# Two token tiles of gathered rows summed between the first up products, and the shared down weights loaded during the expert steps

**Profiler page.** How to read it: one execution, slowest core, us unless ns; L and a number is a source line. 1 busy time by engine, 2 the same in 40 slices (tenths; PEclk the granted TensorE clock), 3 DMA queues, 4 the chain that set the end, 5 groups by cost and what they waited for, 6 DMA issues and landing times. The chain is left out here.

```text
span 2142.8 us, 32631 instructions; the slowest of 8 cores (2118.8 to 2142.8 us)
## 1 busy us (share of the span) xinstructions
PE 1824.9 (85%) x9891; PEld 906.4 (42%) x9891; DVE 939.8 (44%) x2125; ACT 721.6 (34%) x1037; POOL 795.4 (37%) x844
## 2 busy tenths in 40 slices
PE   4899999998968636889997999998999999888751
PEld 2444444443535413444443454554445455343220
DVE  5544444443646631223332333333333233268877
ACT  2422222222635512323332333333333333244432
POOL 0010000000446643444443554554545453345652
PEclk9999999999988758999998999999999999999976
DMA  8799999999999368697888879788865966799997
GB/s 209 99 131 129 123 124 122 121 120 135 155 164 196 92 156 238 170 277 196 230 236 217 248 187 237 193 242 222 228 164 151 291 186 181 194 306 312 314 321 260
DMA packets 137383, 421.96 MB, mean 197 GB/s; under 512 B 50273, under 2 KB 50664, under 8 KB 126208
## 3 DMA queue, kind: packets, MB, share of 16 engines
q0 software_dynamic: 98192, 286.79, 67.8%
q1 hardware_dynamic: 39024, 133.10, 17.1%
HBM read 1048.55 MB, written 155.21 MB: 562 GB/s over the span
## 5 line engine op out<-in xcount | busy, mean ns | idle before, releaser
L463 PE MATMUL pj<-xn_fm,wa 128*128 128x512 bf16 x2048 | 450.1, 383 | 7.2 <-ACT xn_fm L507 7.2
L1068 PE MATMUL pu<-big,xT 128*128 128x512 bf16 x1032 | 260.9, 398 | 65.1 <-DMA big<-pc,widx 65.1
L463 PEld LDWEIGHTS pj<-xn_fm,wa 128*128 128x128 bf16 x2048 | 201.9, 99 | 254.2 <-issue 18.0
L1194 DVE TENSOR_TENSOR hd<-sg,pu 128x512 bf16<-128x512 f32 x159 | 109.4, 688 | 389.4 <-PE pu L1068 279.5
L1127 ACT ACTIVATE ys<-pyy 128x512 f32<-128x512 f32 x159 | 94.9, 597 | 496.9 <-PE pyy L1081 421.2
L1081 PE MATMUL pyy<-big,hT 128*128 128x512 bf16 x1032 | 252.0, 388 | 1.3 <-DVE hT L1185 1.2
L1058 PE MATMUL pg<-big,xT 128*128 128x512 bf16 x1032 | 245.5, 381 | 3.7 <-ACT xT L1121 2.5
L984 POOL DMA_INDIRECT xg<-ln,xidx x159 | 160.0, 1006 | 204.2 <-PE pxt L1048 194.3
L579 POOL DMA_INDIRECT big<-wf,widx x129 | 127.7, 990 | 183.8 <-PE pu L1068 128.3
L1247 POOL DMA_INDIRECT big<-y,slot x128 | 147.3, 1151 | 118.3 <-DVE big L1424 81.0
L1153 DVE COPY ys<-pyy 128x512 f32<-128x512 f32 x159 | 110.0, 692 | 182.2 <-PE pyy L1081 157.4
(11 more groups left out here) (221 smaller groups left out, 2106.6 us busy)
## 6 DMA issues: line engine op xcount, KB each, us to landing
y<-ys SPq DMA_DIRECT2D x159, 512.0 KB
pc<-wp POOLq DMA_DIRECT2D x48, 1024.0 KB, 47.7
big<-x SPq DMA_DIRECT2D x32, 512.0 KB, 12.1
wa<-wa POOLq DMA_DIRECT2D x16, 1024.0 KB, 35.4
xc<-x SPq DMA_DIRECT2D x16, 512.0 KB, 22.7
x<-x SPq DMA_DIRECT2D x16, 512.0 KB
out<-big SPq DMA_DIRECT2D x16, 512.0 KB
big<-wout POOLq DMA_DIRECT2D x4, 1024.0 KB, 23.9
```

Of the source, the lines that this page charges most:

```text
L463: last = t.matmul(pj[n % 6][:, :], wa[hc % 3][:, kc, k, :], xn_fm[:, kc, tt * 512:(tt + 1) * 512], start=(kc == 0), stop=(kc == DC - 1))
L1068: last = t.matmul(pu[:, :], xT[k % 2][:, c, :], wb[l][:, 4096 + 512 * c:4608 + 512 * c], start=(c == 0), stop=(c == DC - 1))
```

**Starting point.**

| What | Value |
|---|---|
| Time before, median of 3 (lowest to highest) | 2129.74 us (2128.81 to 2143.31) |
| Profiled execution, its own time | 2144.36 us |
| Profiled execution, span of the slowest core (core 1) | 2142.8 us |
| Spans of the eight cores | 2118.8 to 2142.8 us |
| Granted TensorE clock, mean of the cores | 0.925 to 0.931 |
| TensorE (PE) busy over the span | 1824.9 us (85%) |
| VectorE (DVE) busy over the span | 939.8 us (44%) |
| ScalarE (ACT) busy over the span | 721.6 us (34%) |
| GpSimd (POOL) busy over the span | 795.4 us (37%) |
| DMA moved | 421.96 MB, mean 197 GB/s |

**Task.**

```python
# x: (8, 2048, 1024), one sequence to a core
x = x + _layernorm(_L0_attn_ref(_layernorm(x), ...))       # gated scan layer, its products and a scan
x = x + _layernorm(_L0_ffn_ref(_layernorm(x), ...))        # the layer that the change touches

def _L0_ffn_ref(hidden_states, ...):
    x = hidden_states.reshape(-1, H)                        # H = 1024
    topk_idx, topk_w = _gate(x, gate_w, gate_bias)          # 8 of 32 experts for each token, and their weights
    g = einsum('th,eih->eti', x, expert_gate)               # I = 512
    u = einsum('th,eih->eti', x, expert_up)
    outs = einsum('eti,ehi->eth', silu(g) * u, expert_down)
    gathered = take_along_axis(transpose(outs, (1, 0, 2)), topk_idx[:, :, None], axis=1)
    final = (gathered * topk_w[:, :, None]).sum(1)          # 8 rows to a token
    shared = _mlp(x, shared_gate, shared_up, shared_down)   # 1024 -> 1024 -> 1024
    return final + shared
```

**Change tried.** Eight of the last expert steps take the lists 4, 0, 1, 3, 4, 0, 1, 3, so list 2 has its last step at step 149 (`ENDS`) and not at the end. Its weight buffer is now the tile `over`, whose space also holds the shared down weights `shd` and the turned rows `lnT0` of the first group. The shared down weights are loaded in four DMAs at steps 151 to 154, where there were two at the start of the last stage. The rows of the second group (`lr[0]`) are loaded after step 149's store. In the last stage the first 16 gathered rows, those of token tiles 0 and 1, are summed between the first eight `middle` calls (1, 2, 2, 2, 2, 2, 2, 3 of them), and both tiles add `psd` last. The tiles from 2 on are as before. `down(1)` waits for tile 0's addition, `down(2)` for tile 1's.

```diff
@@ -46,7 +46,8 @@
 
 
     lists = [l for r in range(3, LISTS) for l in range(r)]
-    lists += [k % LISTS for k in range(NST - len(lists))]
+    lists += [k % LISTS for k in range(NST - len(lists) - 8)]
+    lists += [4, 0, 1, 3, 4, 0, 1, 3]
     length = [lists.count(l) for l in range(LISTS)]
     first = [sum(length[:l]) for l in range(LISTS)]
     seen = [0] * LISTS
@@ -59,6 +60,7 @@
 
 
 STEPS, FIRST = visits()
+ENDS = max(t for t, x in enumerate(STEPS) if x[0] == 2)
 NCONST = 13 + len(FIRST) - 1
 
 
@@ -221,7 +223,7 @@
     d_lr = [signal(f"ln_rows_landed{i}") for i in range(2)]
     t_lt = signal("ln_rows_turned")
     s_lt = signal("ln_turned_copied")
-    v_py0 = signal("first_shared_added")
+    v_py = signal("shared_added_last")
     d_x1f = [signal(f"x1_back{i}") for i in range(2)]
     t_sg = signal("sh_gate_product")
     s_sg = signal("sh_silu_made")
@@ -570,7 +572,8 @@
     plg = ps(sC, "plg", [128, NTOK, NE])
     prk = ps(sC, "prk", [128, 512])
 
-    wb = [big[:, l * (NF + NP) * CH:(l + 1) * (NF + NP) * CH] for l in range(LISTS - 1)]
+    quarter = [big[:, q * (NF + NP) * CH:(q + 1) * (NF + NP) * CH] for q in range(4)]
+    wb = quarter[0:2] + [None] + quarter[2:4]
     begin = [[x[0] for x in STEPS].index(l) for l in range(LISTS)]
 
     def gather_gate(g, t, last_weight):
@@ -953,15 +956,19 @@
     sS = ExitStack()
     shg = sb(sS, "shg_sb", [128, DC, DM], BF16)
     shu = sb(sS, "shu_sb", [128, DC, DM], BF16)
-    lnT0 = sb(sS, "lnT0", [128, DC, 512], BF16)
+
+    over = sb(sS, "over", [128, (NF + NP) * CH], BF16)
+    wb[2] = over[:, :]
+    shd = over[:, 0:DC * DM].rearrange("p (c d) -> p c d", d=DM)
+    lnT0 = over[:, DC * DM:DC * (DM + 512)].rearrange("p (c n) -> p c n", n=512)
+    lr = [sb(sS, "lr0", [128, 4, DM], BF16)]
     sE = ExitStack()
-    wb.append(sb(sE, "wb4", [128, (NF + NP) * CH], BF16)[:, :])
+    ys = [sb(sE, f"ys{i}", [128, DM]) for i in range(YR)]
     xg = [sb(sE, f"xg{i}", [128, DM], BF16) for i in range(XR)]
     xT = [sb(sE, f"xT{i}", [128, DC, 128], BF16) for i in range(2)]
     sg = sb(sE, "sg", [128, NI])
     hd = [sb(sE, f"hd{i}", [128, NI], BF16) for i in range(2)]
     hT = [sb(sE, f"hT{i}", [128, 4, 128], BF16) for i in range(2)]
-    ys = [sb(sE, f"ys{i}", [128, DM]) for i in range(YR)]
     k8f = sb(sE, "k8f", [128, 8])
     kd = sb(sE, "kd", [128, NE])
     ws = sb(sE, "ws", [128, NTOK])
@@ -1028,6 +1035,10 @@
                     src, dst = (shg_d, shg) if q < DC else (shu_d, shu)
                     q %= DC
                     d_shw.on(g.dma_start(dst[:, q, :], src[:, q, :]), 16)
+                if ENDS + 2 <= t < ENDS + 6:
+                    q = t - ENDS - 2
+                    g.wait_ge(t_dn.sem, ENDS + 1)
+                    d_shd.on(g.dma_start(shd[:, 2 * q:2 * q + 2, :], shd_d[:, 2 * q:2 * q + 2, :]), 16)
 
         @block.sync
         def _(y):
@@ -1036,6 +1047,10 @@
                 y.wait_ge(v_yh.sem, t + 1)
                 j = STEPS[t][2]
                 d_y[t % YR].on(y.dma_start(y_d[128 * j:128 * j + 128, :], ys[t % YR][:, :]), 16)
+                if t == ENDS:
+                    y.wait_ge(d_ln2.sem, 16 * NTOK)
+                    d_lr[0].on(y.dma_start(lr[0][:, :, :], bass.AP(
+                        ln2_d.tensor, 512 * DM, [[DM, 128], [128 * DM, 4], [1, DM]])), 16)
 
         @block.tensor
         def _(t):
@@ -1114,6 +1129,7 @@
                 s.wait_ge(t_xt.sem, k + 1)
                 if k >= NST:
                     n = 128 * (k - NST)
+                    s.wait_ge(t_dn.sem, ENDS + 1)
                     s_xt.on(s.activation(lnT0[:, :, n:n + 128], pxt[k % 2][:, :, :], AF.Copy))
                     return
                 if k >= 2:
@@ -1215,9 +1231,8 @@
 
 
     sF = ExitStack()
+    mid = [sb(sF, f"mid{i}", [128, DC, 512], BF16) for i in range(2)]
     lnT1 = sb(sF, "lnT1", [128, DC, 512], BF16)
-    shd = sb(sF, "shd_sb", [128, DC, DM], BF16)
-    mid = [sb(sF, f"mid{i}", [128, DC, 512], BF16) for i in range(2)]
     sgl = [sb(sF, f"sgl{i}", [128, 512]) for i in range(2)]
     rows = [big32[:, i * DM:(i + 1) * DM] for i in range(RR)]
     x1f = [big32[:, i * DM:(i + 1) * DM] for i in range(RR, RR + 2)]
@@ -1229,14 +1244,12 @@
     psu = [ps(sF, f"psu{i}", [128, 512]) for i in range(2)]
     psd = ps(sF, "psd", [128, DM])
     plt = [ps(sF, f"plt{i}", [128, 1024], BF16) for i in range(2)]
-    lr = [sb(sF, f"lr{i}", [128, 4, DM], BF16) for i in range(2)]
+    lr.append(sb(sF, "lr1", [128, 4, DM], BF16))
     lnT = [lnT0, lnT1]
 
     with nc.Block(no_gpsimd_drain=True) as block:
         @block.gpsimd
         def _(g):
-            for q in range(2):
-                d_shd.on(g.dma_start(shd[:, 4 * q:4 * q + 4, :], shd_d[:, 4 * q:4 * q + 4, :]), 16)
             for i in range(YR):
                 g.wait_ge(d_y[i].sem, 16 * len(range(i, NST, YR)))
             g.wait_ge(v_w8.sem, 1)
@@ -1253,7 +1266,6 @@
                 d_lr[(grp - 1) % 2].on(y.dma_start(lr[(grp - 1) % 2][:, :, :], bass.AP(
                     ln2_d.tensor, 512 * grp * DM, [[DM, 128], [128 * DM, 4], [1, DM]])), 16)
 
-            ln_rows(1)
             ln_rows(2)
             for i in range(3):
                 y.wait_ge(d_x1[i].sem, 16 * len(range(i, NTOK, 3)))
@@ -1308,9 +1320,9 @@
             def down(i):
                 grp = i // 4
                 t.wait_ge(v_mid.sem, 8 * grp + 8)
-                if i == 1:
-                    t.wait_ge(v_py0.sem, 1)
-                elif i >= 2:
+                if 1 <= i <= 2:
+                    t.wait_ge(v_py.sem, i)
+                elif i > 2:
                     t.wait_ge(v_row.sem, KE * (i - 1) + 1)
                 for c in range(DC):
                     for h in range(2):
@@ -1321,7 +1333,7 @@
             t.wait_ge(d_shw.sem, 16 * 2 * DC)
             for n in range(8):
                 gateup(n)
-            t.wait_ge(d_shd.sem, 32)
+            t.wait_ge(d_shd.sem, 64)
             for i in range(NTOK):
                 down(i)
                 if i == 0:
@@ -1347,9 +1359,9 @@
 
             def square(i):
                 s.wait_ge(v_row.sem, KE * (i + 1))
-                if i == 0:
-                    s.wait_ge(v_py0.sem, 1)
-                else:
+                if i < 2:
+                    s.wait_ge(v_py.sem, i + 1)
+                if i >= 1:
                     s.wait_ge(s_qf.sem, i)
                 s_qf.on(s.activation(fj[:, :], acc[i % 3][:, :], AF.Square, accum_out=fst["sq"][:, i:i + 1]))
 
@@ -1424,19 +1436,22 @@
                     v_row.on(v.scalar_tensor_tensor(acc[i % 3][:, :], rows[n % RR][:, :], w8[:, i, k:k + 1], before,
                                                     ALU.mult, ALU.add, **total))
 
-            def first_sum():
-
-                done = 0
-                for n in range(8):
-                    middle(n)
-                    for _ in range((0, 0, 0, 1, 1, 2, 2, 2)[n]):
-                        row(0, done, acc[0][:, :] if done else None)
-                        done += 1
-                v.wait_ge(t_sd.sem, 1)
-                v.wait_ge(v_row.sem, KE)
-                v_py0.on(v.scalar_tensor_tensor(acc[0][:, :], acc[0][:, :], 1.0, psd[:, :], ALU.mult, ALU.add,
-                                                accum_out=col("sum", 0)))
-                v.wait_ge(v_py0.sem, 1)
+            def shared(i):
+
+                v.wait_ge(t_sd.sem, i + 1)
+                v.wait_ge(v_row.sem, KE * (i + 1))
+                v_py.on(v.scalar_tensor_tensor(acc[i][:, :], acc[i][:, :], 1.0, psd[:, :], ALU.mult, ALU.add,
+                                               accum_out=col("sum", i)))
+                v.wait_ge(v_py.sem, i + 1)
+
+            def first_rows():
+
+                n = 0
+                for c in range(8):
+                    middle(c)
+                    for _ in range(3 if c == 7 else 2 if c else 1):
+                        row(n // KE, n % KE, acc[n // KE][:, :] if n % KE else None)
+                        n += 1
 
             def gather_sum(i):
                 v.wait_ge(t_sd.sem, i + 1)
@@ -1460,9 +1475,15 @@
                 step(v.scalar_tensor_tensor(col("ta", i), col("sum", i), -1.0 / DM, col("rf", i), ALU.mult, ALU.mult))
                 v_nb.on(v.tensor_tensor(col("nb", i), col("ta", i), c1[:, i:i + 1], ALU.subtract))
 
-            first_sum()
+            for i in range(YR):
+                v.wait_ge(d_y[i].sem, 16 * len(range(i, NST, YR)))
+            first_rows()
+            shared(0)
             for i in range(NTOK):
-                if i >= 1:
+                if i == 1:
+                    variance(0)
+                    shared(1)
+                elif i > 1:
                     gather_sum(i)
                 if i < NTOK - 4:
                     middle(8 + 2 * i)
```

**Effect.** The kernel now needs 1.3% more time.

The changed kernel takes 2163.42 us (median of 3, 2162.0 to 2164.66) where the kernel before took 2129.74 us (2128.81 to 2143.31) on the same chip. The ratio is 1.0126 with a 95% interval of 1.0078 to 1.0173: it is slower, by 27 us by the ratio (the medians lie 33.7 apart). Some executions of every kernel here run at a lower granted clock and take longer; those in which the mean clock of some core fell under 0.915 are left out of everything that follows. The eight spans of the profiled execution, against the kernel before (core: before, after), say at once that this isn't one kernel that got slower everywhere: 0: 2137.5, 2115.6; 1: 2142.8, 2078.1; 2: 2125.6, 2133.6; 3: 2136.3, 2092.3; 4: 2131.1, 2160.5; 5: 2127.6, 2135.1; 6: 2130.9, 2139.6; 7: 2118.8, 2125.1. Their mean falls by 8.8 us, from 2131.3 to 2122.5, and the largest, which is the time, rises by 17.7.

The account below looks back on a forecast made before the run. The prediction took the last stage to be bound by its DMA (0.97 busy, 313 GB/s). Savings of 10 and 5 us, less 2 us for a DMA gap, gave 13 us off 2129.74: 2117 us, range 2103 to 2130.

Parts of the forecast that it names:

- The last stage is bound by its DMA: Last stage, 1862 to 2131 us: DMA 0.97 busy at 313 GB/s; moving 3.1 MB out of it saves 10 us.
- The slow opening: First 24 us of the last stage, at 191 GB/s: half of 9.4 us, 5, goes with the down weights.
- The early loads: Last expert steps: 2 MB of shared down weights and 1 MB of rows load where DMA is 0.26 to 0.27 busy.
- VectorE takes no row from 1879.92 us until 1900.73: Last stage before the change, from the first down product's start; afterwards 16 rows are summed by then, refilling the ring sooner.
- Row 16 is taken at about 1900 us: Last stage: row 16 waits for the third down product; a DMA gap of up to 5 us, 2 us taken off.
- The rival: Last stage ring dry for 20 us, last experts' gathers delayed a few us: about 2137 us; over 1% slower had chance 0.06.
- the 13 us off the last stage: Last stage: 10 us for moved bytes and 5 for the opening, less 2 for the DMA gap at row 16.

**Why the prediction was wrong.**

The prediction said 2117 us, 0.6% less. The measured time is 2163.42 us, 1.3% more by the ratio of the runs. The main cause is the new dealing of the expert steps, which the prediction took to be free, together with a last stage that gives nothing back on the cores which that dealing makes the last ones. To empty list 2's buffer sooner, one tile goes from list 2 to list 3, and every change of expert of list 3 comes five steps later. On core 4 it then meets those of lists 2 and 4: in steps 0 to 150 TensorE waits 88.6 us for weights where it waited 67.4, these steps take 1001 us where they took 972, and the first row gather is at 1848 us where it was at 1826. With the dealing alone core 4 went from 2083 to 2140 us (medians of 9 executions against 12 of the kernel before) and core 3 from 2141 to 2091. With the whole change but each list's old tiles, core 4's waits for weights were back at 57 us, and the two executions took 2139.89 and 2148.81 us where the kernel before had a median of 2145.0.

Neither half makes the loss alone. The dealing alone didn't make the kernel slower (ratio 1.0022, 0.9995 to 1.0049), since on that chip core 4 had 58 us to give. And with the dealing taken back the kernel was only as fast as before, not 13 us faster. The slowest core was core 1 and is now core 4: between these two, in the profiled executions, the first gather comes 7.2 us later and the last stage takes 10.5 us longer, where the prediction had 0 and 13 us less.

Point by point:

- *The last stage is bound by its DMA, and the DMA needs 10 us less for 3.1 MB that move out of it.* Borne out on cores 0 to 3 only: 12.0 us less in the mean, with the rest of the stage at 313 GB/s as before. Some 4 of the 12 need not be the change's, as an unchanged last stage took 3.8 us less there in another trace, on another chip. On cores 4 to 7 the stage took 6.7 us more in the mean.
- *The slow opening (191 GB/s) goes half away with the down weights, 5 us.* Right, and more: on core 1 the opening 24 us went to 287 GB/s.
- *The early loads use idle DMA time in the last steps.* Not quite free: they cost up to 13 us in the last eight steps, by core (core 0 takes 59 to 66 us for them with the loads and 54 to 55 without, core 6 50 to 59 against 47, core 4 47 to 56 against 47).
- *Before, VectorE takes no row from 1879.92 us until 1900.73.* Misread by a little: two more rows are worked on until 1882.35 us.
- *Row 16 is taken at about 1900 us, 59 us after the first gather, with a DMA gap of up to 5 us, so 2 us come off.* Mis-sized. Row 16 came 64 to 69 us after the first gather on cores 0 to 3 and 74 to 88 on cores 4 to 7. On core 1 the DMA was 0.24 busy for 11 us, and on core 4 it stood still for 28 us (share 0.01). The prediction counted when the rows would be there and guessed when the third down product would be. Its guess, 1900 us, is the time at which the second one ended before. Two more pairs of gate and up products (1.73 us each product) and a down product (3.47 us) come behind that, 10.4 us more, so the profile before gives 1911 us or later, 70 us after the first gather. The new sums don't shorten that way, and put 13 rows ahead of the last middle. With the old sums put back into the changed kernel the time didn't change (medians 2173.9 and 2174.7 us), so the order of the sums was not what decided.
- *The rival: a ring that runs dry for 20 us, and late weights for the last experts, 2137 us.* The dry ring came true. Late weights came in two places: in the last eight steps, 3 us on core 4 in the profiled execution, and in the steps before, 21 us on core 4, which are the dealing's and not the four loads'.

Two steps failed. The first is a term that the prediction put at nothing, and did not even write down: the effect of the new dealing on the expert steps, and so on the time of the first gather. It had read the dealing as a change of the last eight steps, while a list's length sets where the next list begins, and so which tile every later step of that list works on. The other is the 13 us off the last stage, which cores 4 to 7 didn't give. Behind both stands that the time was worked out on core 1, the slowest core before. Core 1 ended at 2078.1 us, 65 us sooner, and that was worth nothing.

What stays open: why signals of TensorE, for which the other engines wait, come late in the last stage on cores 4 to 7 and not on 0 to 3, up to 23 us in the changed kernel. It was so in all five traces with the new dealing. In those with the old tiles they were late on cores 0 to 3 in the kernel before (up to 13.7 us among the first eight products), on 4 to 7 with the new sums alone, and on six cores of both dies with the whole change but the old tiles. Neither the die nor the number of queued gathers alone settles it. On the same cores, and only there, the trace also lacks some of these signals' records (25 to 30 of 33 are left for the gate products on cores 4 to 7 of the changed kernel). Late signals alone don't lengthen the stage either. In the three kernels that load the down weights in the last stage, the cores with late signals and those without took 297.2 and 299.4 us for it in the mean (before), 291.6 and 293.4 (the dealing alone), 300.8 and 300.7 (the new sums alone). With the weights loaded early and the new dealing they took 306.1 and 285.2 us (the changed kernel), 296.7 and 285.4 (again, on another chip), 296.0 and 286.8 (with the old sums), 313.6 and 283.9 (with the second eight gathers held back). So the gap between the dies goes with early loads and late signals together; that the signals are its cause is not shown, and no kernel had the early loads alone.

**What to carry to other kernels.**

Where cores work on different data, a time is a maximum: read every core's span before and after, cut the one that became slowest into its stages, and only then ask which part of the change did it. A schedule dealt out in lists is one object; to shorten one list by a tile moves the boundary, and with it every load of the next one, on all steps and not only where the order was edited. To feed a prefetch ring faster is worth only what its consumer takes: price the time at which the next row can be taken, not the time at which it has landed.

**What the runs showed of the hardware.**

While 16 gathers of 512 KB were queued, semaphores that TensorE raises came up to 23.3 us after the last matmul of the product had begun (0.4 us is usual in the same traces), although the profile draws the matmuls as ended; the waiting engines show it as "remote" (24.86 us on ScalarE of core 4). With the second eight gathers held back it was at most 9.2 us in the first 20 us. The page "Perfetto Trace Analysis" of the Trainium skill (Tensor Engine Instruction) says that the profiler computes a matmul's end from its size and that the semaphore follows only once PSUM has acknowledged the bytes. The trace agrees that the semaphore comes behind the drawn end, 1857.14 us by the drawing and 1879.1 us by the semaphore; which of the two is nearer to the matmul's real end, no run here shows.

The same program differs by core by more than most changes are worth. Over twelve executions of the kernel before on one chip, the medians of the cores run from 2083 to 2141 us (each core works on its own tokens), and the part ahead of the first expert step, which nothing here touched, took 778 to 798 us on core 4 over the eight traces.
